# A vision block with attention and sixteen experts: front and attention rewritten, with q/k split by TensorE and ScalarE and the routing later in the order

## The chip, the core and the metric

The kernel runs on one core of a Trainium2 chip. The metric is the device time of one execution in microseconds (us). Three executions of the kernel before took 260.73, 261.83 and 262.22 us, median 261.83. Engines carry the names of the profile: PE is TensorE, DVE is VectorE, ACT is ScalarE, POOL is GpSimd, SP is SyncE, which here only issues DMAs.

## The reference

Four images of 3x112x112 become 196 tokens of width 192 each. Then three parts follow:

- **Tokens.** Input and weight are quantised to 255 levels by their own maximum, multiplied, and a bias is added: `h`.
- **Attention.** `h + attn(layernorm(h))`, 12 heads of width 16, with biases on q, k, v and on the output.
- **Experts.** `h + x + moe(x)` with `x = layernorm(h)`: a router picks the top 2 of 16 experts, and expert e computes `gelu(x @ W1[e] + b1[e]) @ W2[e] + b2[e]`, weighted by its softmax probability.

Everything must agree with float32 closely enough that the same two experts are chosen for each token. This is why q and k are not simply rounded to bf16: each value is split into three bf16 parts, whose sum is the float32 value. The score matmul then contracts over stacked parts.

## The kernel before

**Stages.** The *front* loads the input and weights, quantises, and computes `h` for all images. The *attention* runs over images b = 0 to 3 and heads s = 0 to 11. The *routing* of each image ends in four indirect DMAs that scatter token rows into the experts' slots (L521). The *experts* follow, 16 of them, each with 24 matmuls of W1 (L1229), 6 GELUs (L662) and 12 matmuls of W2 (L1243). A *tail* gathers the results and writes them.

**The order.** `schedule()` (L72) writes out one list of work items by hand; every engine walks the same list and executes its own share of each item, so an item's place in the list is its place in every queue, including SP's and POOL's. The items of image b are:

- A1: transpose of the normalised tokens; A2q and A2k (L1068): the q and k projections in float32; A3: the v projection.
- B (12 per image, L1084): scores of two heads for one half of the queries, for their maximum only, which DVE reduces (L831). N (L1101): the maxima are transposed and written as two bf16 rows to `mxp`.
- C (12 per image, L1107): transposed scores of a head, from which the maxima are subtracted by a matmul with `pick` (L1120); ACT takes the exponential (L619). Two PSUM banks alternate, so C of step n waits for the exponential of step n-2.
- values (L1039): for each group of four heads, probabilities times v, in banks 4 and 5 in turn; ACT copies the group out (L565).
- D1, D2, D3: division by the sums, transposes, output projection. DVE adds it to `h` (L859) and computes the moments. The inverse root is a first guess and three Newton steps: 11 small instructions on DVE (L421 to L738), or 14 on POOL for images 0 and 1. L (L742) normalises.
- E1, E2, G, E3: transpose, router logits, the choice of two experts (`choose`, L756, 13 small DVE instructions up to the mask), ranks within the experts, and the slots (`place`, L789).

**The split of q and k** (L600 to L612, L426). ACT copies a projection out of PSUM twice per half, once as float32 with its bias, once as the bf16 first part. Three subtractions over 96x392 elements then give the other parts. POOL does these for q and k of all images, save k of image 0 (DVE). SP writes the parts to DRAM (L337) and reads them back (L344) as stacks `qst` and `kst`, 9 DMAs per image; B of the image waits for all of them (L1088).

**Other work on POOL.** Zero fills of the unused partitions 96 to 127 of ten tiles (L446 to L460), among them `room`, which also holds the stacks; the constant `pick` (L463); the output bias added to `h` (L479); a copy of the normalised rows and the sum `base` (L502, L504); the scatter DMAs.

**Fill work.** `stay_awake` (L1006) issues matmuls whose result nobody reads; their counts are in `AWAKE` (L50), `AWAKE_MAXIMA` (one before each B of image 0), `AWAKE_TOKENS` (16) and `AWAKE_COUNTS` (26).

**Weights of the experts.** SP issues the loads of experts 0 to 7 beside the C items (L352), in the same queue as the parts' stores and the stacks' loads, and the others while the experts run.

## Time and profile before

| | us |
|---|---|
| median of three runs | 261.83 |
| time of the profiled execution | 262.13 |
| its span, first to last instruction | 260.3 |
| PE busy | 205.8 (79%) |
| DVE busy | 131.1 (50%) |
| POOL busy | 102.1 (39%) |
| ACT busy | 86.1 (33%) |

The span is cut by what happens in it: the first B of image 0 starts at 45.92 us, its first C at 61.80, the last head's values at 131.56, the scatter of the last image at 152.82, and the first expert at 162.30. The shares of busy time are averages over these stages, which have different limits, so the rows below are read stage by stage. The granted clock of PE is given as a share of full speed: 1.00 is 2.4 GHz and 0.50 is 1.2 GHz.

### The profile page before, as it was taken

The page shows a single profiled execution, that of the slowest core. Times are in us where ns is not written, and L with a number is a line of the kernel's source. Part 1 is how long each engine was busy: PE and PEld are TensorE (multiplying, and loading weights), DVE is VectorE, ACT ScalarE, POOL GpSimd, SP SyncE. Part 2 cuts the span into 40 slices and gives each one's busy share as a digit, 9 for nine tenths or more (in the row PEclk, how much of TensorE's full clock was granted, in tenths as well). Part 3 has the DMA queues.
Part 4 walks back from the last instruction along what each step waited for, and adds up shares of the span by engine and source line. Part 5 has one row for each costly group of instructions (what it writes and reads, how often), then busy time and mean ns, then how long its engine had stood idle before and what let it go on. Part 6 is the DMA issues. An engine that isn't in the chain of part 4 may idle for free.

```text
span 260.3 us, 4356 instructions
## 1 busy us (share of the span) xinstructions
PE 205.8 (79%) x1539; PEld 166.9 (64%) x1544; DVE 131.1 (50%) x387; ACT 86.1 (33%) x223; POOL 102.1 (39%) x141
## 2 busy tenths in 40 slices
PE   0049668689999969775889974999999999999940
PEld 0025446368767647454546431999999999999930
DVE  0879899856538467767353530181221221252145
ACT  2003224024663533543120210335445345345400
POOL 8963166335630230466314241017766632112100
PEclk9999999679999999999557998699999999999996
DMA  7990017631596999998401004418999997300063
GB/s 181 268 261 4 1 42 180 135 62 36 124 257 137 254 255 299 300 248 241 137 2 47 1 26 120 148 30 272 293 285 238 262 250 228 122 15 25 25 182 98
DMA packets 27149, 39.65 MB, mean 152 GB/s; under 512 B 8159, under 2 KB 20982, under 8 KB 27126
## 3 DMA queue, kind: packets, MB, share of 16 engines
q1 hardware_dynamic: 20566, 33.25, 48.3%
q10 hardware_dynamic: 4256, 3.30, 5.2%
q0 software_dynamic: 2304, 2.80, 3.8%
q8 instruction: 13, 0.21, 0.4%
q14 instruction: 10, 0.08, 0.1%
HBM read 30.15 MB, written 10.40 MB: 156 GB/s over the span
## 4 chain that ended last, share of the span: by engine, by line
PE 55%; DVE 28%; DMA 7%; issue 5%; POOL 3%; SPq 0%; ACT 0%; POOLq 0%; DVEq 0%
PE ps L1229 17%; PE ps L1243 11%; DVE mx L831 4%; PE ps L1052 4%; PE ps L1009 4%; DVE xn L742 3%; PE ps L1098 3%; DMA con<-consts 3%; PE ps L1074 2%; PE ps L1148 2%; DVE ltb L683 2%; PE ps L1117 2%; DMA h<-halves_out 2%; DVE stats L726 2%; PE ps L1120 2%
## 5 line engine op out<-in xcount | busy, mean ns | idle before, releaser
L662 ACT ACTIVATE room<-ps,ring 128x128 f32<-128x128 f32 x96 | 35.3, 368 | 53.2 <-PE ps L1229 48.0
L1229 PE MATMUL ps<-room,ring 96*128 96x128 f32 x384 | 48.0, 284 | 0.6 <-DVE room L883 0.6
L1229 PEld LDWEIGHTS ps<-room,ring 96*128 96x128 f32 x384 | 47.2, 200 | 1.2 <-issue 1.2
L1243 PE MATMUL ps<-ring,room 128*128 128x192 f32 x192 | 33.9, 326 | 0.0
L528 POOL DMA_INDIRECT halves_out<-room x15 | 14.7, 978 | 46.5 <-DVE room L980 45.6
L1009 PE MATMUL ps<-con,wtq 128*128 128x512 bf16 x107 | 28.6, 398 | 5.1 <-DVE mx L831 2.3
L831 DVE TENSOR_REDUCE mx<-ps 98x2 f32<-98x392 f32 x48 | 25.0, 561 | 12.1 <-PE ps L1098 11.8
L1243 PEld LDWEIGHTS ps<-ring,room 128*128 128x128 f32 x192 | 30.9, 190 | 0.0
L883 DVE COPY room<-ps 96x256 f32<-96x256 f32 x16 | 6.7, 419 | 40.0 <-PE ps L1190 40.0
L1009 PEld LDWEIGHTS ps<-con,wtq 128*128 128x128 bf16 x112 | 11.2, 102 | 16.4 <-DVE mx L831 3.3
L1117 PE MATMUL ps<-room 128*98 128x196 bf16 x96 | 20.7, 260 | 0.9 <-ACT x_sb L619 0.7
L521 POOL DMA_INDIRECT slots<-rows,slotu x16 | 15.6, 978 | 14.1 <-DVE slotu L801 7.7
L1120 PE MATMUL ps<-mxp,xq 128*98 128x196 bf16 x96 | 20.2, 255 | 0.0
L938 DVE TENSOR_TENSOR room<-ps,ringb 128x192 f32<-128x192 f32 x16 | 5.7, 357 | 24.0 <-PE ps L1243 24.0
L537 POOL DMA_INDIRECT slots<-rows,room x16 | 15.5, 968 | 5.1 <-issue 5.1
L1098 PE MATMUL ps<-room 128*98 128x196 bf16 x96 | 15.6, 266 | 1.4 <-DVE mx L831 0.6
L1117 PEld LDWEIGHTS ps<-room 128*98 128x98 bf16 x96 | 12.3, 128 | 4.3 <-issue 1.9
L428 POOL TENSOR_TENSOR parts_room<-qk_room,parts_room 96x392 bf16<-96x392 f32 x7 | 6.6, 936 | 21.4 <-ACT parts_room L609 21.4
L619 ACT ACTIVATE x_sb<-ps 98x392 f32<-98x392 f32 x24 | 11.8, 497 | 9.3 <-PE ps L1120 9.1
L619 ACT ACTIVATE prob_more<-ps 98x392 f32<-98x392 f32 x24 | 11.8, 497 | 9.2 <-PE ps L1120 9.0
L1074 PE MATMUL ps<-xnT,wqkv_sb 128*96 128x196 f32 x64 | 12.9, 354 | 2.0 <-DVE vaug L820 1.8
L1098 PEld LDWEIGHTS ps<-room 128*98 128x98 bf16 x96 | 9.8, 129 | 7.0 <-DVE mx L831 3.5
(191 smaller groups left out, 318.5 us busy)
## 6 DMA issues: line engine op xcount, KB each, us to landing
ring<-w SPq DMA_DIRECT2D x17, 579.0 KB, 9.6
ring<-w SPq DMA_DIRECT2D x17, 576.0 KB, 9.3
room<-parts_out SPq DMA_DIRECT2D x28, 73.5 KB, 2.8
parts_out<-parts_room SPq DMA_DIRECT2D x8, 220.5 KB, 3.4
ringb<-b SPq DMA_DIRECT2D x17, 96.0 KB, 11.6
slots<-padrow ACTq DMA_DIRECT2D x4, 388.0 KB, 9.8
halves_out<-padrow SPq DMA_DIRECT2D x1, 1176.0 KB
slots<-padrow ACTq DMA_DIRECT2D x1, 1164.0 KB, 11.6
```

What stands on the lines that cost most here:

```text
L521: nc.gpsimd.indirect_dma_start(slots, bass.IndirectOffsetOnAxis(slotu[:, b, k, i:i + 1], axis=0), rows[k][:, 2 * b + i, :], None, bounds_c ...
L537: nc.gpsimd.indirect_dma_start(slots, bass.IndirectOffsetOnAxis(extra_slot[:, k, e:e + 1], axis=0), rows[k][:, e, :], None, bounds_check=( ...
L619: nc.scalar.activation(prob(n)[0:TP, :, :], ps[0:TP, 2 + n % 2, 0:2 * NQ].rearrange("p (k n) -> p k n", k=2), ACT.Exp, scale=HD ** -0.5).t ...
L662: nc.scalar.activation(hT[:, m, :], ps[:, (FC * e + m) % 4, 0:CAP], ACT.Gelu, bias=ring2[:, e % RING, FC * D + m:FC * D + m + 1]).then_inc ...
L831: V.tensor_reduce(mx[:, i // 6, 2 * (i % 6):2 * (i % 6) + 2], ps[0:TP, n % 2, 0:2 * NQ].rearrange("p (h n) -> p h n", h=2), AX, ALU.max).t ...
L1009: mm(ps[:, bank, :], wtq[:, 0, 0:P], con[:, 0:256].bitcast(BF16), start=True, stop=True)
L1074: last = mm(ps[0:KC, bank, NQ * g:NQ * (g + 1)], wqkv_sb[:, k, at + KC * g:at + KC * (g + 1)], xnT[:, k, :], start=(k == 0), stop=(k == 1))
L1098: last = mm(ps[0:TP, n % 2, NQ * j:NQ * (j + 1)], qst[:, b % 3, hd, TP * qt:TP * (qt + 1)], kst[:, b % 3, hd, :], start=True, stop=True)
L1117: mm(ps[0:TP, 2 + n % 2, NQ * kt:NQ * (kt + 1)], kst[:, b % 3, s, TP * kt:TP * (kt + 1)], qst[:, b % 3, s, :], start=True, stop=False)
L1120: last = mm(ps[0:TP, 2 + n % 2, NQ * kt:NQ * (kt + 1)], pick[:, s, :], mxp[:, b % 2, :], start=False, stop=True)
L1229: last = mm(ps[:, (FC * e + m) % 4, 0:CAP], ring1[:, r, FF * k + P * m:FF * k + P * (m + 1)], xsT[:, side(e), k, :], start=(k == 0), stop= ...
L1243: last = mm(ps[:, 4 + side(e), 0:D], hT[:, m, :], ring2[:, r, D * m:D * (m + 1)], start=(m == 0), stop=(m == FC - 1))
```

## The change

It does the following.

- **Split.** A2 (one item for q and k together) computes three tiles of 128 rows in two PSUM banks. ACT copies each bank as bf16 part 0; new items S1 and S2 multiply the part just taken by minus the identity and accumulate it onto the bank, so that the rest stays there, and ACT copies the rest as the next part. Six ACT copies and four bf16 matmuls per image take the place of eight ACT copies and six subtractions. Each part is stored by its own DMA (3 per image instead of 2) and the stacks are read by 12 DMAs of 16 partitions instead of 9 of 16 to 48.
- **Biases** of q, k, v and output stand in row 96 of the weight tiles, against a row of ones in the activations; weights are loaded with all 128 rows, so these tiles need no fill. The score and value matmuls now contract over 96 and 98 rows, and `room`, `x_sb` and others are no longer filled.
- **POOL** keeps four short fills, the scatter DMAs, and one `pow` per image and layernorm, which replaces the inverse root on both engines. `pick`, the copy of rows, `ltb` and the v copy go to ACT; `base` goes to DVE beside experts 8 to 11.
- **DVE** interleaves moments and normalisation of the images in the front; `choose` uses the instructions for the 8 largest and their indices.
- **Order.** B of the next image is spread one per step; N moves from step 6 to the end of the stage; E1 of an image comes at the end of the stage of its D3, before the next image's C, and E2, E3 in the stage after; for image 2, E1, E2 and E3 move behind the last C and lie among D1, D2, D3 and L of image 3.
- **Banks.** Single pieces rotate over banks 5, 6, 7 (before: 6, 7); values use bank 4 alone, so each group waits until ACT has copied the last one. The `pick` matmul is one of 392 columns instead of two of 196.
- **Fill counts** change: 6 and 30 for `AWAKE_TOKENS` and `AWAKE_COUNTS`, none beside B, others as shown.

```diff
-STACK = (((0, 1, 0), (1, 1, 0), (2, 1, 0), (3, 1, 1), (4, 1, 1), (5, 1, 2)),
-         ((0, 3, 0), (3, 2, 0), (5, 1, 0)))
+STACK = (((0, 1, 2), (3, 4), (5,)), ((0, 3, 5), (1, 4), (2,)))
...
-AWAKE = {("A1", 0): 2, ("A3", 0): 4, ("A1", 1): 2, ("A3", 1): 8,
-         ("D1", 3): 2, ("D2", 3): 3, ("D3", 3): 22, ("E1", 3): 3, ("E2", 3): 12}
-AWAKE_MAXIMA = (1, 0, 0, 0)
-AWAKE_TOKENS = 16
-AWAKE_COUNTS = 26
+AWAKE = {("A1", 0): 2, ("A3", 1): 4, ("S2", 1): 6,
+         ("D1", 3): 4, ("D2", 3): 4, ("D3", 3): 14, ("E1", 3): 3, ("E2", 3): 10}
+AWAKE_TOKENS = 6
+AWAKE_COUNTS = 30
...
+    order = [(kind, 0, 0) for kind in ("A1", "A2", "A3", "S1", "S2")]
+    order += [(kind, 1, 0) for kind in ("A1", "A2", "A3", "S1", "S2")]
+    beside = {0: ("A1", 2), 2: ("A2", 2), 4: ("A3", 2), 6: ("S1", 2), 8: ("S2", 2)}
+    for s in range(H):
+        order.append(("B", 0, s))
+        if s in beside:
+            order.append((*beside[s], 0))
+    order.append(("N", 0, 0))
+    counts = (2, 1, 1, 1, 1, 1, 1, 1, 1, 1, 1, 0)
+    for b in range(IMG):
+        beside = {0: [("E2", b - 2)], 1: [("G", b - 2)], 4: [("D1", b - 1), ("E3", b - 2)], 6: [("D2", b - 1)],
+                  8: [("D3", b - 1)], 9: [("L", b - 1)], 11: [("N", b + 1), ("E1", b - 1)]}
         if b == 0:
-            beside.update({0: [("A1", 3)], 2: [("A2q", 3)], 4: [("A2k", 3)]})
+            beside = {1: [("A1", 3)], 3: [("A2", 3)], 5: [("S1", 3)], 7: [("S2", 3)], 11: [("N", 1), ("R", 3)]}
+        if b == 1:
+            beside[3] = [("A3", 3)]
+        if b == IMG - 1:
+            beside[11] = []
+        done = 0
...
+            order.append(("C", b, s))
+            if b + 1 < IMG:
+                order += [("B", b + 1, done + i) for i in range(counts[s])]
+                done += counts[s]
             order += [(kind, c, 0) for kind, c in beside.get(s, []) if 0 <= c < IMG]
...
+    last, late = IMG - 1, IMG - 2
+    order += [("E1", late, 0), ("D1", last, 0), ("E2", late, 0), ("G", late, 0), ("D2", last, 0), ("D3", last, 0),
+              ("E3", late, 0), ("L", last, 0), ("E1", last, 0), ("E2", last, 0), ("G", last, 0), ("E3", last, 0)]
...
+            def store_parts(b):
+
+                for p in range(PARTS):
+                    sp.wait_ge(part_ready, 2 * PARTS * b + 2 * p + 2)
+                    sp.dma_start(parts_out[b, p].rearrange("(t p) n -> p t n", p=P),
+                                 parts[:, p, :].rearrange("p (t n) -> p t n", t=TILES)).then_inc(part_stored[p], 16)
+
+            def load_stacks(b):
+
+                for p in range(PARTS):
+                    sp.wait_ge(part_stored[p], 16 * (b + 1))
+                    for i, stack in ((0, qst), (1, kst)):
+                        for row in STACK[i][p]:
+                            sp.dma_start(stack[HD * row:HD * (row + 1), b % 3, :, :],
+                                         parts_out[b, p, D * i:D * (i + 1), :].rearrange("(f h) n -> f h n", h=H)
+                                         ).then_inc(stack_in, 16)
...
+                if kind == "S2":
+                    store_parts(b)
+                if kind == "S2" and b < 3:
+                    load_stacks(b)
+                if kind == "R":
                     sp.wait_ge(st_done, H * (b - 2))
...
-            nc.gpsimd.memset(room[KC:P, :], 0.0).then_inc(padded, 1)
...
-            pool.wait_ge(tok_done, IMG)
-            nc.gpsimd.tensor_tensor(pick, ident[:, 0:H].unsqueeze(2).to_broadcast([P, H, TP]),
-                                    ident[:, LOW:LOW + H].unsqueeze(2).to_broadcast([P, H, TP]),
-                                    ALU.add).then_inc(pick_ready, 1)
...
+            def root(tiles, count):
+
+                pool.wait_ge(var_ready, count)
+                some = slice(tiles[0], tiles[-1] + 1)
+                nc.gpsimd.tensor_tensor(rstd[:, some], var[:, some], power[:, some], ALU.pow).then_inc(rstd_ready, 1)
...
-                if kind == "A2k":
-                    for i in range(2):
-                        if b or i == 0:
-                            pool.wait_ge(whole_ready[i], b + 1)
-                            split(nc.gpsimd, i, link)
...
-                    nc.gpsimd.tensor_copy(rows[1][:, 2 * b:2 * b + 2, 0:D],
-                                          rows[0][:, 2 * b:2 * b + 2, 0:D]).then_inc(rows_ready, 1)
-                    nc.gpsimd.tensor_tensor(base[:, 2 * b:2 * b + 2, :], h[:, 2 * b:2 * b + 2, :],
-                                            rows[0][:, 2 * b:2 * b + 2, 0:D], ALU.add).then_inc(base_ready, 1)
+                if kind == "D3":
+                    root(range(2 * b, 2 * b + 2), IMG + b + 1)
...
+            nc.scalar.copy(ltb[:, :], con[0:TP, C_LT:C_LT + TP]).then_inc(ltb_ready, 1)
+            nc.scalar.activation(minus[:, :], ident, ACT.Copy, scale=-1.0).then_inc(minus_ready, 1)
+            nc.scalar.copy(pick, con[:, C_PICK:C_PICK + H].unsqueeze(2).to_broadcast([P, H, TP])).then_inc(pick_ready, 1)
...
+            def take_parts(b, p):
+
+                for i, (at, width) in enumerate(((0, XW), (XW, YW))):
+                    if p == 0:
+                        computed(act, "A2", b, i)
+                        if b:
+                            for q in range(PARTS):
+                                act.wait_ge(part_stored[q], 16 * b)
+                    else:
+                        act.wait_ge(rest_ready, 2 * (PARTS - 1) * b + 2 * (p - 1) + i + 1)
+                    nc.scalar.copy(parts[:, p, at:at + width],
+                                   ps[:, bank_of("A2", b, i), 0:width]).then_inc(part_ready, 1)
+                    if p == PARTS - 1:
+                        act.wait_ge(part_ready, 2 * PARTS * b + 2 * p + i + 1)
+                        act.sem_inc(freed_by("A2", b, i), 1)
...
+                if kind in ("A2", "S1", "S2"):
+                    take_parts(b, ("A2", "S1", "S2").index(kind))
...
+                    nc.scalar.copy(vaug[:, b % 3, :, :, 0:HD],
+                                   ps[0:TP, bank_of(kind, b), 0:2 * D].rearrange("p (t h d) -> p t h d", t=2, h=H)
+                                   ).then_inc(freed_by(kind, b), 1)
...
+                    nc.scalar.copy(rows[1][:, 2 * b:2 * b + 2, 0:D], rows[0][:, 2 * b:2 * b + 2, 0:D]
+                                   ).then_inc(rows_ready, 1)
...
+                link(last)
+                some = slice(tiles[0], tiles[-1] + 1)
+                V.tensor_scalar(var[:, some], mv[:, some, 1], EPS, None, ALU.add).then_inc(var_ready, 1)
...
-                V.tensor_reduce(second[:, :], others[:, :, :], AX, ALU.max).then_inc(second_known, 1)
-                dve.wait_ge(second_known, b + 1)
-                link(V.tensor_tensor(second_sel[:, :, :], others[:, :, :], over_experts(second[:, :]), ALU.is_ge))
...
+                for t in range(2):
+                    last = V.max(best[:, t, :], logits[:, t, :])
+                link(last)
+                for t in range(2):
+                    last = V.max_index(best_at[:, t, :], best[:, t, :], logits[:, t, :])
+                link(last)
+                link(V.tensor_tensor(oh[:, :, t2, :],
+                                     con[0:TP, C_EXPERT:C_EXPERT + NE].unsqueeze(1).unsqueeze(1)
+                                     .to_broadcast([TP, 2, 2, NE]),
+                                     best_at[:, :, 0:2].rearrange("p t k -> p k t").unsqueeze(3)
+                                     .to_broadcast([TP, 2, 2, NE]), ALU.is_equal))
                 if b:
                     dve.wait_ge(acc_ready, b)
                 V.tensor_tensor(maskb[:, :, :], oh[:, 0, t2, :], oh[:, 1, t2, :], ALU.add).then_inc(mask_ready, 1)
+                V.tensor_tensor(lg[:, :, :], logits, over_experts(best[:, :, 0]),
+                                ALU.subtract).then_inc(freed_by("E2", b), 1)
+                V.tensor_tensor(second[:, :], best[:, :, 1], best[:, :, 0], ALU.subtract).then_inc(second_known, 1)
...
+            for b in range(IMG):
                 embed(b)
-            dve.wait_ge(h_ready, IMG)
-            layernorm(range(2, 4), xn1, xn1_ready)
-            dve.wait_ge(whole_ready[1], 1)
-            split(V, 1, link)
+                if b:
+                    first_norm(b - 1)
+                dve.wait_ge(h_ready, b + 1)
+                moments(range(2 * b, 2 * b + 2))
+            first_norm(IMG - 1)
...
+                if LAST - 3 - IMG <= e < LAST - 3:
+                    two = slice(2 * (e - LAST + 3 + IMG), 2 * (e - LAST + 3 + IMG) + 2)
+                    V.tensor_tensor(base[:, two, :], h[:, two, :], rows[0][:, two, 0:D],
+                                    ALU.add).then_inc(base_ready, 1)
...
+            pe.wait_ge(padded, 4)
+            pe.wait_ge(minus_ready, 1)
+            pe.wait_ge(ltb_ready, 1)
...
-                    if group >= 2:
-                        pe.wait_ge(oT_ready, group - 1)
+                    if group:
+                        pe.wait_ge(oT_ready, group)
...
+                if kind == "A2":
+                    read_out(pe, "A1", b)
+                    for i, tiles in ((0, (0, 1)), (1, (2,))):
+                        bank_is_free(pe, kind, b, i)
+                        for n, tile in enumerate(tiles):
+                            for k in range(2):
+                                last = mm(ps[:, bank_of(kind, b, i), NQ * n:NQ * (n + 1)],
+                                          wqkv_sb[:, k, P * tile:P * (tile + 1)], xnT[:, k, :],
+                                          start=(n == 0 and k == 0), stop=False, skip_group_check=True)
+                        last.then_inc(misc_ready, 1)
+                if kind in ("S1", "S2"):
+
+                    p = ("S1", "S2").index(kind)
+                    for i, (at, width) in enumerate(((0, XW), (XW, YW))):
+                        pe.wait_ge(part_ready, 2 * PARTS * b + 2 * p + i + 1)
+                        mm(ps[:, bank_of("A2", b, i), 0:width], minus[:, :], parts[:, p, at:at + width],
+                           start=False, stop=(p == 1), skip_group_check=True).then_inc(rest_ready, 1)
...
-                    stay_awake(AWAKE_MAXIMA[b], n % 2)
...
-                           start=True, stop=False)
-                        last = mm(ps[0:TP, 2 + n % 2, NQ * kt:NQ * (kt + 1)], pick[:, s, :], mxp[:, b % 2, :],
-                                  start=False, stop=True)
+                           start=(kt == 0), stop=False, skip_group_check=True)
+                    last = mm(ps[0:TP, 2 + n % 2, 0:2 * NQ].rearrange("p (k n) -> p k n", k=2), pick[:, s, :],
+                              mxp[:, b % 2, :].unsqueeze(1).to_broadcast([P, 2, NQ]),
+                              start=False, stop=True, skip_group_check=True)
...
+    def padded(m, bias=0.0):
+        rows = np.zeros((P, 2, m.shape[1]), np.float32)
+        rows[0:KC] = chunks(m)
+        rows[KC, 0] = bias
+        return rows
```

## Rows read from the trace of the kernel before

**Rows 1.** Windows: length, busy (count) of PE, PEld, DVE, ACT, POOL; clock, DMA, GB/s

```profile
0.00:15.54 15.54, 0.00 (x1) 0.03 (x1) 8.31 (x6) 1.49 (x2) 14.75 (x18) 1.00 0.94 231
15.54:28.39 12.85, 10.09 (x45) 5.40 (x45) 11.02 (x36) 2.49 (x4) 3.60 (x6) 1.00 0.33 82
28.39:45.92 17.53, 13.25 (x71) 9.66 (x73) 16.56 (x46) 6.39 (x18) 9.38 (x10) 1.00 0.38 87
45.92:61.80 15.88, 12.44 (x66) 9.16 (x68) 9.78 (x17) 2.94 (x9) 4.82 (x6) 0.79 0.42 91
61.80:76.25 14.45, 13.50 (x135) 10.34 (x133) 7.45 (x16) 9.26 (x24) 9.19 (x10) 1.00 0.58 132
76.25:91.06 14.81, 14.31 (x150) 10.65 (x148) 9.81 (x24) 6.81 (x17) 1.70 (x9) 1.00 0.82 210
91.06:108.50 17.44, 14.24 (x154) 10.27 (x153) 12.55 (x40) 7.53 (x20) 4.83 (x21) 1.00 1.02 286
108.50:131.56 23.06, 15.41 (x140) 11.05 (x140) 14.15 (x67) 8.12 (x22) 12.06 (x19) 0.81 0.75 202
131.56:152.82 21.26, 18.91 (x101) 10.79 (x104) 10.48 (x54) 3.37 (x8) 5.98 (x11) 0.80 0.05 15
...
162.30:260.30 98.00, 87.96 (x660) 87.17 (x660) 30.56 (x84) 37.69 (x103) 31.92 (x33) 0.95 0.60 166
```

**Rows 2.** Timeline, first 23 us: start, us, engine, line, tile

```profile
7.08 5.97 POOL L455 MEMSET room<- 32x7056 f32 x1
7.42 5.70 DVE L683 CAST ltb<-con 98x98 bf16<-98x98 f32 x1 [6.07 <-DMA con<-consts]
...
21.97 0.61 DVE L719 SCALAR_TENSOR_TENSOR h<-ps,sc,rowb 98x384 f32<-98x384 f32 x1
```

**Rows 3.** DMA issues: KB each, median us to landing

```profile
room<-parts_out SPq DMA_DIRECT2D x28, 73.5 KB, 2.8
...
wt_sb<-wtok SPq DMA_DIRECT2D x1, 144.0 KB, 6.8
```

**Rows 4.** Timeline: small instructions of the inverse root on DVE and POOL, and normalise

```profile
23.55 2.07 DVE L421 TENSOR_SCALAR nw<-mv 98x2 f32<-98x2 f32 x1
...
27.61 0.67 DVE L742 TENSOR_SCALAR xn<-h,mv,rstd 98x192 f32<-98x192 f32 x2
...
89.28 0.19 POOL L492 TENSOR_TENSOR nw<-rstd 98x2 f32<-98x2 f32 x1
```

**Rows 5.** Timeline: splitting and reading back image 0

```profile
31.50 0.41 ACT L609 ACTIVATE parts_room<-ps,qkb_sb 96x196 bf16<-96x196 f32 x1
...
32.61 0.95 POOL L428 TENSOR_TENSOR parts_room<-qk_room,parts_room 96x392 bf16<-96x392 f32 x1 [3.18 <-ACT parts_room L609]
...
38.52 4.50 SPq L344 DMA_DIRECT2D room<-parts_out  x9
```

**Rows 6.** Chain that ended last: start, us, what

```profile
62.50 2.08 DVE mx L831 x4
...
68.33 1.33 PE ps L1074 x8
69.66 0.08 PE ps L1117
...
70.00 0.47 PE ps L1052 x8
...
162.30 5.31 PE ps L1229 x24
```

**Rows 7.** Waits of PE: total us, times, longest

```profile
PE ps L1155 <- DVE rows L742: 7.7, 3, 4.1
```

**Rows 8.** Timeline of the last image's routing

```profile
147.28 0.19 DVE L760 TENSOR_REDUCE top<-ps 98x2 f32<-98x32 f32 x1 [2.20 <-PE ps L1162]
...
149.75 0.19 DVE L780 TENSOR_TENSOR maskb<-oh 98x32 bf16<-98x32 f32 x1
...
154.11 0.96 POOL L521 DMA_INDIRECT slots<-rows,slotu  x1 [0.30 <-issue]
```

343 lines of the change are left out of this document (105 added, 238 removed).

## The prediction

> **What bounds the kernel now.** I read the windows by stage first [rows 1], then the chain that ended last, and in each stage the wait that ends last. From 162.30 us on, the experts and the tail take 98 us, with PE busy for 87.96 of them. The change leaves this stretch alone, so all it can do is make it start earlier. Ahead of it every stage has another limit. In the front DVE is busy for 8.31 of 15.54 us, 11.02 of 12.85 and 16.56 of 17.53, much of that not work: a cast of 98x98 elements takes 5.70 us and ends as a fill on POOL does [rows 2], and an add over two elements per partition takes 2.07 us [rows 4]. From 61.80 to 131.56 PE leads: it is busy 13.50 of 14.45 us, 14.31 of 14.81, 14.24 of 17.44 and 15.41 of 23.06, the last at a mean clock of 0.81. The sum of PE's work did not grow in the last two; they are long because of waits for L [rows 7] and of the clock.
>
> **Front to the first h.** The cast goes to ACT and the long fill is gone. DVE then waits for the token weights, issued at 1.18 and landed 6.8 later, at 8.0 [rows 3], instead of going on at 13.1: 5.1 us. The padding DMAs start about 1.4 us sooner, since ACT has three loads fewer to issue, and share the queues with the input; I take 0.2 off. `h` of image 0 starts at 17.1 instead of 21.97.
>
> **To the normalised tokens.** From h to the end of L742 it was 6.3 us (21.97 to 28.28) [rows 2, 4]. Now: h 0.6, moments 0.95, the variance 0.2, two hand-overs 0.2, pow, normalise 0.67, with the next h beside it. No row shows pow. The nearest below is POOL's product on the same shape, 0.19 [rows 4], the nearest above its subtraction over 392 elements, 0.95 [rows 5]; pow is a longer function on the small shape, so I take 0.5, nearer the first. Sum 3.1: tokens at 20.2, against 28.3.
>
> **Split and stacks.** Transpose, copy and A2's first tiles take 0.5, 0.5 and 1.33 (8 pieces like [rows 6]), so part 0 can be taken from 22.9. An ACT copy of 196 columns takes 0.41 [rows 5], of 392 about 0.5. A3 lies before S1 on PE (1.3), so S1 starts at 24.8 and part 2 is ready at 27.1. POOL's three subtractions at 0.95 for each of q and k [rows 5] are gone. SP then issues the last store (0.4) and 12 loads at 4.50/9 = 0.5 each [rows 5], to 33.5; the last lands about 3 later (2.8 as a median [rows 3], 3.4 before the first B). B starts at **36.5** instead of 45.92: **-9.4**. Image 1 has to come through ACT, which waits until image 0's parts are stored; its stacks land near 45, ahead of its first B near 48. A second price for the 12 loads: if they did not overlap at all, 12 x 2.8 = 34 us. Nine were issued in 4.50 and B began 3.4 after the last, so they do overlap here. The Trainium skill (SBUF — State Buffer, "Can I just issue two DMAs to hit both halves?") says that two transfers on different partitions serialise; by that rule more and narrower loads speak against this change.
>
> **B of image 0.** It took 15.88 us at a mean clock of 0.79 [rows 1]: (1 - 0.79) x 15.88 / 0.5 = 6.7 us of it at 0.50. Twelve maxima at 0.52 (4 in 2.08 [rows 6]) are 6.3; A1, A2, A3 of image 2 on PE are 0.4, 2.0, 1.3, half of it beside the maxima; N and its two DVE rows add 1.3. At full clock this is 9.5, wholly at 1.2 GHz about 13. The fill before each B is gone and PE idles some 2 us before the first one, so I take 11.0: **-4.9**. First C at 47.5.
>
> **The four stages of C.** A C costs 4 x 0.085 = 0.34 (one of four is the 0.08 of [rows 6]), values 2 x 0.47 per four heads, a B 0.17, a projection 1.33 [rows 6].
> - Stage 0: C 4.1, B 2.1, values 1.9, A1, A2 and S of image 3 2.9, N 0.3, so 11.3. B one per step takes away the waits for pairs of maxima (2.08 and others in the chain [rows 6]). But N now stands last, and the next C waits for it: 0.3 + 0.8 + hand-overs. I take 13.2 (was 14.45).
> - Stages 1 and 2: C, B, values 9.0, D of an image 2.4, E1 0.4, N 0.3, and 1.3 for A3 or 1.0 for E2 and E3: 13.2. On top come N 0.8 and E1, which stands three heads behind D3 while its tokens need moments, pow and L with two maxima between: 3.5 us against 2.3 of PE's work, 1.2, and small waits 0.6. So 15.8 (was 14.81), slower. In stage 2 pow stands in POOL's queue behind the four scatters of image 0, 4 x 1.27 (0.96 each and 0.30 between [rows 8]); they begin some 4.5 after step 4 and end about 1 us after the variance is there: 16.8 (was 17.44).
> - Stage 3: C 4.1, values 2.8, D 2.4, E2 and E3 1.0: 10.3, and about 2.5 of waits: 12.8 (was 23.06). Three waits for L, 7.7 in sum [rows 7], two of them here, leave this place, with the fall of the clock that followed the longest (4.1), and E1 to E3 of image 2 move behind.
>
> Together 58.6 against 69.8: **-11.2**. Cost at nothing: the copies of v and rows on ACT (5 ACT-us per stage are free: busy 9.26, 6.81, 7.53, 8.12 [rows 1]; without this cover 0.5 each); the single bank of values, since the copy out starts with the wait that ends C (0.1 to 0.3 per group if ACT is late); the broadcast `pick` matmul saves at most one weight load each; `base` on DVE beside the experts, where DVE is busy 30.56 of 98 [rows 1].
>
> **After the last C.** Before: 21.26 us at clock 0.80 [rows 1]. At full clock now: values 0.94 and the wait for the one bank 0.35; D1 with DVE's division 2.1; fill, E2 of image 2 and D2 2.0; D3 1.3; h, moments, pow 2.4; fourteen fills (3.0) delay E3 of image 2, whose slots (1.6) lie before L on DVE: 3.1; L to the logits 2.7; choice 1.4 instead of 2.65 (147.28 to 149.94 [rows 8]); ranks, slots, hand-over 2.8. Sum 19.1: **-2.2**. No row shows the two new DVE instructions. Four at 0.19 [rows 8] are the low end, four at 0.5 the high one; I take 0.25, because the operands are as small. The scatters of image 2 (5.1) end some 1.5 us before those of image 3 can start.
>
> **The sum.** 9.4 + 4.9 + 11.2 + 2.2 = 27.7. The profiled execution took 262.13, 0.3 above the median of the three, so it stands for them. 262.1 - 27.7 = **234.4**. A measurement here tells about 0.5% (1.3 us) from no change.
>
> **Rivals.**
> - *The clock holds after the last C and into the experts* (chance 0.13). The first expert's W1 takes 5.31 us [rows 6], twice what full clock would make it, after 3 us without work; 30 fills instead of 26 shorten that gap by 0.9. With this and stage B at 9.5: 234.4 - 2.6 - 1.5 - 2 = 228. For it: fewer long waits. Against: the same 8 us of scatter and load.
> - *The ends of the stages cost more* (0.20). N and E1 at step 11, pow behind the scatters at 0.95 or more, ACT late for exponentials because of part copies: 2.5 us in each of four stages, 244.
> - *PE falls to 1.2 GHz for most of the attention* (0.04, the side slower than before). Fill is removed beside B and PE starts that stage after a pause. In the present trace the mean clock is 0.79, 0.81 and 0.80 in three windows [rows 1], and it went to 0.50 there after PE had been without work for 2 to 4 us (4.1 the longest [rows 7]). The Trainium skill (TensorE: Matmul & The Clock Gate, "What's actually happening") says that the gate follows how busy PE has recently been; by that rule removing fill speaks against the change. PE's work from first to last C is 47.6 us at full clock. At half, the excess is up to 47.6 less some 8 of waits, 274. It turns the sign where over 28 of the 48 are at 1.2 GHz. Against: three stages at clock 1.00 without fill [rows 1].
> - *Stack loads in single file* (0.02): first B 28 us later, and each image 34 us behind the last: over 275.
> - *The front gains nothing*, because input or weights land later (0.02): 244.
>
> **Numbers.** The forecast and its near variants have 0.59 and their own range 229 to 241 (pow 0.2 to 1.0 at four places on the path, B's stage 9.5 to 13, stages 1 to 3 by 1 each). Low 225 takes in the first rival, high 249 the second and half of what lies beyond. Faster 0.94, same 0.01, slower 0.05.
>
> **What would show it.** Right: first B near 36.5, first C near 47.5, last values near 106, scatter near 125, then 107.5 to the end of the span as before; the cast off DVE's path; B's stage with DVE first and no waits on POOL later than 0.5. Wrong: a clock of 0.50 over a C stage, PE idle in front of the first C of a stage by more than 3 us, POOL's pow over 1 us, a first B after 42, or loads of weights for expert 0 landing after the tokens.

## The result and the profile after

The changed kernel takes 251.79 us, the median of ten runs (246.04 to 254.6), beside 261.56 for the kernel before on the same chip. Some executions of each kernel are in a slower state, and the ratios here compare only the others: 0.948 (95% interval 0.942 to 0.954), faster by 5%. The forecast was 234.4, range 225 to 249. The direction was right, the size was not: 10 us were gained by the medians, and 14 by the profiled executions (262.13 to 247.9, span 246.1), where 27.7 were forecast. The windows below are of that one execution, 3.9 us under the median. Their clock is part of the spread: the run of 246.04 us had a mean granted clock of 0.909, that of 254.6 us one of 0.872.

The windows of the changed kernel (from the fourth on they begin at: first B, first C of each of the four stages, last C, first scatter of image 3, first expert). They are cut as [rows 1] but for one place: the fourth C stage ends there at the last head's values, and here 0.1 us ahead of the last C. Columns as there: length, busy time of PE, PEld, DVE, ACT, POOL with counts, granted clock, DMA share, GB/s.

```profile
0.00:9.72 9.72, 0.00 (x0) 0.03 (x1) 2.61 (x5) 1.83 (x4) 4.17 (x15) 1.00 0.81 239
9.72:19.36 9.64, 8.87 (x36) 5.51 (x36) 7.80 (x27) 3.68 (x6) 0.73 (x1) 1.00 1.06 246
19.36:35.22 15.86, 13.29 (x67) 10.57 (x68) 5.73 (x23) 6.47 (x16) 2.08 (x3) 0.89 0.42 101
35.22:45.91 10.69, 8.35 (x56) 6.13 (x54) 6.99 (x14) 3.28 (x8) 0.00 (x0) 0.93 0.84 149
45.91:62.02 16.11, 14.62 (x114) 10.95 (x114) 7.35 (x14) 8.88 (x21) 0.00 (x0) 0.84 0.92 208
62.02:77.97 15.95, 14.19 (x140) 10.24 (x140) 10.36 (x26) 7.72 (x19) 0.69 (x1) 1.00 0.97 221
77.97:98.83 20.86, 18.44 (x146) 13.12 (x146) 13.35 (x46) 7.99 (x22) 5.20 (x7) 0.75 0.73 223
98.83:115.60 16.77, 16.63 (x112) 10.67 (x112) 5.47 (x29) 6.65 (x18) 4.34 (x6) 0.59 0.46 131
115.60:140.06 24.46, 18.53 (x119) 11.25 (x114) 10.38 (x56) 5.57 (x15) 6.15 (x10) 0.86 0.13 42
140.06:149.30 9.24, 5.91 (x27) 2.52 (x27) 0.42 (x1) 0.00 (x0) 3.85 (x4) 1.00 0.32 83
149.30:246.10 96.80, 87.21 (x660) 86.41 (x660) 32.40 (x88) 37.45 (x103) 32.09 (x33) 0.96 0.58 168
```

Read it against the forecast, term by term, in us. The last head's values begin at 117.15 in the changed kernel, and the table counts to there, as [rows 1] and the forecast do:

| stretch | before | forecast | after | after less forecast |
|---|---|---|---|---|
| start to first B | 45.92 | 36.5 | 35.22 | -1.3 |
| B of image 0 | 15.88 | 11.0 | 10.69 | -0.3 |
| four C stages, to the last values | 69.76 | 58.6 | 71.24 | +12.6 |
| last values to scatter of image 3 | 21.26 | 19.1 | 22.91 | +3.8 |
| from there to the end | 107.5 | 107.5 | 106.04 | -1.5 |

The rows of after sum to 13.4 more than forecast, the 13.5 by which 247.9 missed 234.4. The front and B's stage gave what was promised. The C stages are 1.5 us longer than before where 11.2 were to be gained, and the stretch behind them is longer too. The forecast had taken all four stages at full clock. The clock column has 0.84, 0.75 and 0.59 for three of them, and 0.86 for the stretch behind.

Finer windows of the same kernel, put round the places where the granted clock was 0.50:

```profile
45.91:51.00 5.09, 5.09 (x27) 4.55 (x28) 2.17 (x4) 2.21 (x5) 0.00 (x0) 0.50 0.75 163
75.50:77.97 2.47, 0.71 (x7) 0.48 (x6) 1.84 (x5) 1.16 (x4) 0.00 (x0) 1.00 1.05 260
78.70:88.70 10.00, 10.00 (x65) 7.24 (x67) 6.58 (x26) 2.86 (x9) 0.43 (x2) 0.50 0.87 287
98.83:112.60 13.77, 13.63 (x83) 8.66 (x84) 4.05 (x24) 5.25 (x15) 2.43 (x4) 0.51 0.45 130
129.80:136.70 6.90, 6.58 (x24) 3.81 (x26) 1.86 (x13) 2.70 (x6) 4.34 (x6) 0.51 0.15 44
```

PE worked 0.71 of 2.47 us up to 77.97, at full clock, and then ten us at 1.2 GHz without a gap. The other stretches begin in the same way, at the N of image 0, behind the N of image 3, and behind the wait for the last tokens. Columns for the waits of PE: what it waited for, us in total, times, the longest.

```profile
PE ps L1053 <- DVE mx L774: 4.4, 4, 1.9
PE ps L1065 <- DVE mxp L785: 2.6, 4, 0.8
PE ps L1104 <- DVE rows L703: 2.2, 1, 2.2
PE ps L1097 <- ACT oTT L595: 1.0, 1, 1.0
```

The first two rows are the change's new stage ends: N stands last, waits for the last maxima, and the next C waits for N. In the kernel before, work stood behind N, for image 0 two projections of image 2, and the first C waited for nothing:

```profile
59.00 0.33 PE L1105 MATMUL ps<-con,mx 98*12 98x98 f32 x2 [0.75 <-DVE mx L831]
59.17 1.49 PE L1074 MATMUL ps<-xnT,wqkv_sb 128*96 128x196 f32 x8
60.50 1.46 PE L1081 MATMUL ps<-wqkv_sb,xnT 128*98 128x192 f32 x8
61.80 0.25 PE L1117 MATMUL ps<-room 128*98 128x196 bf16 x1
```

The longest of the new waits in the timeline (start, us, engine, line, tile; in brackets the idle time ahead and its releaser):

```profile
94.63 0.96 POOL L474 DMA_INDIRECT slots<-rows,slotu  x1 [0.30 <-issue]
...
94.75 0.17 DVE L699 TENSOR_SCALAR var<-mv 98x2 f32<-98x2 f32 x1
...
95.62 0.72 POOL L444 TENSOR_TENSOR rstd<-var,power 98x2 f32<-98x2 f32 x1
...
96.38 0.67 DVE L703 TENSOR_SCALAR rows<-h,mv,rstd 98x192 f32<-98x192 f32 x2 [0.99 <-POOL rstd L444]
96.97 0.55 DVE L774 TENSOR_REDUCE mx<-ps 98x2 f32<-98x392 f32 x1
97.67 0.33 PE L1053 MATMUL ps<-con,mx 98*12 98x98 f32 x2 [1.93 <-DVE mx L774]
...
98.83 0.46 PE L1065 MATMUL ps<-room 96*98 96x196 bf16 x2 [0.49 <-DVE mxp L785]
99.08 0.53 PE L1068 MATMUL ps<-mxp,pick_room 128*98 128x392 bf16 x1
```

The last maxima of B stand on VectorE behind the tokens of L, these behind the power, and this behind the fourth scatter of image 0: the variance was ready at 94.92, the power ran at 95.62. The broadcast `pick` matmul behind the pause is stamped 0.53 where 0.33 is usual, and the granted clock is 0.50 from there on.

So there are two theories. **The clock**: the new pauses are short, but they drop PE to half clock, and that is the 16 us of the third and fourth row. **The order**: the waits themselves, and what they queue behind, are the 16 us, and the clock only goes with them. Fill matmuls in a pause tell these apart: they keep the clock, and change no wait.

### The profile page after: what moved, and what is told of

Read it like the earlier page. It is cut to its first block, busy times and chain, and to the rows that moved or that the text cites. A ratio compares the mean times of both kernels' runs of the same rounds, so it can differ in the third digit from the quotient of the medians.

```text
span 246.1 us, 4097 instructions
## 1 busy us (share of the span) xinstructions
PE 206.0 (84%) x1463; PEld 167.4 (68%) x1467; DVE 102.9 (42%) x328; ACT 89.5 (36%) x226; POOL 59.3 (24%) x80
## 4 chain that ended last, share of the span: by engine, by line
PE 70%; DVE 11%; DMA 7%; issue 5%; POOL 3%; ACT 3%; SPq 1%; POOLq 0%; ACTq 0%; DVEq 0%
PE ps L1178 17%; PE ps L1192 12%; PE ps L951 5%; PE ps L1017 4%; PE ps L1065 4%; PE ps L995 4%; PE ps L1068 3%; PE ps L1046 3%; DMA wt_sb<-wtok 2%; DVE mx L774 2%; POOL slots L474 2%; PE ps L1031 2%; PE ps L955 2%; PE ps L1111 2%; PE ps L1097 2%
## 5 line engine op out<-in xcount | busy, mean ns | idle before, releaser
L1178 PE MATMUL ps<-room,ring 96*128 96x128 f32 x384 | 47.3, 282 | 0.6 <-DVE room L820 0.6
L1178 PEld LDWEIGHTS ps<-room,ring 96*128 96x128 f32 x384 | 46.5, 198 | 1.0 <-issue 1.0
L774 DVE TENSOR_REDUCE mx<-ps 98x2 f32<-98x392 f32 x48 | 26.1, 564 | 27.2 <-PE ps L1046 27.1
L444 POOL TENSOR_TENSOR rstd<-var,power 98x2 f32<-98x2 f32 x8 | 5.6, 704 | 77.8 <-DVE var L699 77.8
L951 PE MATMUL ps<-con 128*128 128x512 bf16 x79 | 21.0, 412 | 2.0 <-DVE room L827 1.6
L1065 PE MATMUL ps<-room 96*98 96x196 bf16 x96 | 19.8, 296 | 2.9 <-DVE mxp L785 2.6
L1068 PE MATMUL ps<-mxp,pick_room 128*98 128x392 bf16 x48 | 19.5, 406 | 0.0
L1046 PE MATMUL ps<-room 96*98 96x196 bf16 x96 | 18.0, 283 | 0.8 <-DVE mx L774 0.4
L1046 PEld LDWEIGHTS ps<-room 96*98 96x98 bf16 x96 | 11.0, 138 | 9.3 <-DVE mx L774 4.8
L1065 PEld LDWEIGHTS ps<-room 96*98 96x98 bf16 x96 | 12.0, 151 | 7.2 <-DVE mxp L785 3.7
L585 ACT ACTIVATE prob_more<-ps 98x392 f32<-98x392 f32 x24 | 12.0, 498 | 12.7 <-PE ps L1068 12.6
L951 PEld LDWEIGHTS ps<-con 128*128 128x128 bf16 x83 | 8.6, 106 | 10.8 <-issue 2.5
L554 ACT CAST parts<-ps 128x392 bf16<-128x392 f32 (+1 forms) x24 | 9.3, 406 | 11.3 <-PE ps L1017 8.8
## 6 DMA issues: line engine op xcount, KB each, us to landing
slots<-padrow ACTq DMA_DIRECT2D x1, 1164.0 KB, 13.4
```

The costliest lines, as they stand in the source:

```text
L585: nc.scalar.activation(prob(n), ps[0:TP, 2 + n % 2, 0:2 * NQ].rearrange("p (k n) -> p k n", k=2), ACT.Exp, scale=HD ** -0.5).then_inc(exp_ ...
L774: V.tensor_reduce(mx[:, i // 6, 2 * (i % 6):2 * (i % 6) + 2], ps[0:TP, n % 2, 0:2 * NQ].rearrange("p (h n) -> p h n", h=2), AX, ALU.max).t ...
L951: mm(ps[:, bank, :], con[:, 0:64].bitcast(BF16), con[:, 0:256].bitcast(BF16), start=True, stop=True)
L1046: last = mm(ps[0:TP, n % 2, NQ * j:NQ * (j + 1)], qst[:, b % 3, hd, TP * qt:TP * (qt + 1)], kst[:, b % 3, hd, :], start=True, stop=True)
L1065: mm(ps[0:TP, 2 + n % 2, NQ * kt:NQ * (kt + 1)], kst[:, b % 3, s, TP * kt:TP * (kt + 1)], qst[:, b % 3, s, :], start=(kt == 0), stop=False ...
L1068: last = mm(ps[0:TP, 2 + n % 2, 0:2 * NQ].rearrange("p (k n) -> p k n", k=2), pick[:, s, :], mxp[:, b % 2, :].unsqueeze(1).to_broadcast([P ...
```

## The experiments

All edits are against the changed kernel unless said. Times are medians of all executions; "stages" are the four C stages, 0 to 3, from the first C of one to that of the next, and the last one to the last C. Stages, waits and clocks are of one profiled execution.

**1 to 4. One suspect each.** Fill at the stage ends:

```diff
+         ("N", 0): 4, ("N", 1): 4, ("N", 2): 4, ("N", 3): 4,
...
+AWAKE_MAXIMA = 4
...
                 if kind == "N":
+                    stay_awake(AWAKE_MAXIMA, bank)
                     pe.wait_ge(mx_ready, H * (b + 1))
```

> The changed kernel with four fill matmuls (512 columns each) ahead of every N, in N's own bank, and four behind it, ahead of the first C of the next stage; nothing else. In the changed kernel's profile the granted clock falls to 0.50 three times for 6 to 14 us, each time just behind the pause at which N waits for the last maxima, and the four C stages take 69.7 us where 58.6 were forecast. THE CLOCK (my first theory: the pauses at the stage ends cost the clock, and the clock costs the time): stages 0, 2 and 3 come to a granted clock of 0.95 or more, the C stages sum to 60 to 63 us, fill included, and the kernel takes 241 to 245 us (ratio to the kernel before 0.92 to 0.935). THE WAITS (rival: the waits of the order make the stages long, whatever the clock): the stages stay within 1 us of 16.1, 16.0, 20.9 and 16.8, and with 8 fills at each of four ends the kernel takes 252 to 255. A third way: the fill keeps the clock behind the stage ends, but another stretch loses it instead; then the mean clock stays at 0.88 to 0.91 and the time at 248 to 253.

Measured 240.86 (before on this chip 261.48; ratio 0.930, 0.924 to 0.935). Stages 14.25, 16.08, 18.00 and 18.58. Three are at clock 1.00, 1.00 and 0.99. The fourth is not, and the stretch behind it is no shorter:

```profile
92.12 0.34 PE L1055 MATMUL ps<-con,mx 98*12 98x98 f32 x2 [1.92 <-DVE mx L776]
```

Four fills of 0.21 did not cover the wait at its start, and stage 3 ran at a mean of 0.55 (18.42 of 18.58 us busy). The clock theory holds for stages 0 and 2: 4.7 us gained there with more work on PE and nothing moved. The sum, 66.9, missed the expected 60 to 63 by stage 3 alone.

N moved back:

```diff
-    counts = (2, 1, 1, 1, 1, 1, 1, 1, 1, 1, 1, 0)
+    counts = (2, 2, 2, 2, 2, 2, 0, 0, 0, 0, 0, 0)
...
-                  6: [("D2", b - 1)], 11: [("N", b + 1), ("E1", b - 1)]
+                  6: [("N", b + 1), ("D2", b - 1)], 11: [("E1", b - 1)]
```

> The changed kernel with the score pairs B two to a step, as in the kernel before (counts 2,2,2,2,2,2), and N at step 6 of each stage in place of step 11, so that no C waits for maxima at a stage's start; E1 stays at step 11. THE CLOCK: the pause at the stage end shrinks to that of E1 alone, so that the clock falls less often; 243 to 248 us. THE WAITS: the stage ends lose 4 x 2 us of waits at any clock; 243 to 246, and the stages at clock 1.00 too (stage 1, 15.95) shorten by 1.5 to 2. THE PAIRS DOUBLE UP (rival): two B to a step make PE wait for the maxima of DVE within the steps and leave the second half of the stage thin, as in the kernel before, where stage 3 was at 0.81: 250 or more. If stage 1, which is at full clock, does not shorten, the placing of N costs only by the clock.

246.76, ratio 0.953 (0.947 to 0.960): no difference from the change that can be told, though stages 0 and 2 fell to 14.88 (0.89) and 18.50 (1.00). Stage 1, at full clock in both, did not shorten (16.44 for 15.95): PE waits 0.32 us for maxima at N and 1.14 for the tokens of L at its end. In stage 2 it waits 0.74 and 1.12 for maxima within the steps. Stage 3 ran at 0.61, behind a wait of 1.58 for the tokens of L. The pause only moved.

Scatters behind the power (`scatter(b)` is the three waits and four scatters that stood under E3):

```diff
                 if kind == "D3":
                     root(range(2 * b, 2 * b + 2), IMG + b + 1)
+                    if b in (1, 2):
+                        scatter(b - 1)
                 if kind == "E3":
...
+                    if b >= 2:
+                        scatter(b)
```

> The changed kernel with the four scatters of images 0 and 1 issued on GpSimd behind the next image's power, where they stood ahead of it; the sums of the masks stay. In stage 2 of the changed kernel the power of image 1 waited 0.87 us behind scatters, VectorE waited 0.99 us for it, and N followed late. THE WAITS: stage 2 shortens by 1 to 2 us and its pause before N from 1.8 to under 1: 248 to 251. THE CLOCK: the same wait, gone, also spares stage 3 its 13.6 us at clock 0.50 (half of which is loss): 243 to 246. NEITHER: N's wait is that for B's last maxima, which are late for the sake of the maxima before them; the time stays at 251 to 252.

247.97, ratio 0.947 (0.935 to 0.959): the same as the change. The wait ahead of N fell from 1.93 to 1.28, stage 2 from 20.86 to 20.24, and stage 3 was at 0.50 for 6 us in place of 14 (14.00 in all). That is the size of one profile; the ten runs of the change spread over more than it.

E2 behind D2, in the stretch behind the last C:

```diff
-  ("D1", last, 0), ("E2", late, 0), ("G", late, 0), ("D2", last, 0), ("D3", last, 0),
+  ("D1", last, 0), ("D2", last, 0), ("E2", late, 0), ("G", late, 0), ("D3", last, 0),
```

> The changed kernel with E2 and G of image 2 behind D2 of image 3, no longer ahead of it; nothing else. ScalarE's copy of the turned values (oTT) stands behind the exponentials of E2 and G in its queue, and waited 1.2 us for VectorE's choice of experts; after it PE pauses 2.2 us and the clock falls to 0.50 for 7 us. THE WAITS: D3 of image 3 comes 1.2 us earlier, and the stretch behind the last C takes 23 us in place of 24.5: 250 to 251. THE CLOCK: it stays at 1.00 here as well, the ten fills behind E2 of image 3 take 2.1 in place of 3.8, and the stretch takes 19 to 21: 246 to 248. NOTHING: D3 waits elsewhere: 251 to 252.

248.08, ratio 0.955 (0.944 to 0.966): as a whole not to be told from the change. From the last C to the scatter of image 3 it took 22.3 us (116.32 to 138.60) in place of 24.5, between the first two readings.

**5 to 8. Sizes and sums.** All at once: fill behind N as in the first run and ahead of it as below, the scatters behind the power as in the third. The steps of a stage and the order behind the last C are given in short (`E1.2` is E1 of image 2):

```diff
+AWAKE_MAXIMA = (4, 4, 6, 6)
-  {0: E2, 1: G, 4: D1 E3, 6: D2, 8: D3, 9: L, 11: N E1}
+  {0: E1, 2: E2 G, 4: D1, 5: E3, 6: D2, 8: D3, 11: N L}
-  E1.2 D1.3 E2.2 G.2 D2.3 D3.3 E3.2 L.3 E1.3 E2.3 G.3 E3.3
+  E1.2 D1.3 D2.3 E2.2 G.2 D3.3 L.3 E1.3 E3.2 E2.3 G.3 E3.3
-  ("D3", 3): 14
+  ("D3", 3): 18
```

> Everything that the first four runs speak for, in one kernel: fill ahead of N (4, 4, 6 and 6) and behind it (4 each); the scatters of images 0 and 1 behind the next power; and three moves of their own: the second norm (L) behind N on VectorE, so that no maxima queue behind the wait for the power; E1, E2 and E3 one stage later (steps 0, 2 and 5); behind the last C, E2 of image 2 behind D2 of image 3, L and E1 of image 3 ahead of the places of image 2, 18 fills for 14. If both the clock and the waits count: stages of 13.2 to 14.5, 15 to 16, 16 to 17.5 and 13 to 14, clock 0.95 or more in all four, 31 us or less from the last C to the first expert where it was 33.6: 230 to 234 us. If clock alone counts and the moves nothing: 234 to 238. If stage 3 falls to 0.50 again in spite of the fill, the clock there is lost to something other than the pause ahead of N: 238 or more.

239.43, 1.4 us under fill alone (240.86, on another chip). Its time is that of the last reading, but not for the reason given there, since stage 3 kept its clock. Stages 14.25, 15.81, 22.18 and 13.48: the loss had gone from stage 3 to stage 2, at 0.77. Its timeline shows a wait that I had built myself:

```profile
82.97 0.15 DVE L740 TENSOR_TENSOR second<-best 98x2 f32<-98x2 f32 x1
83.09 0.23 ACT L612 ACTIVATE lexp<-lg 98x32 f32<-98x32 f32 x1 [2.22 <-DVE lg L738]
83.23 0.19 ACT L615 ACTIVATE second_exp<-second 98x2 f32<-98x2 f32 x1
83.32 0.48 ACT L593 ACTIVATE x_sb<-ps 98x392 f32<-98x392 f32 x1
...
83.70 0.31 ACT L526 COPY oT<-ps 128x196 f32<-128x196 f32 x1
...
84.06 0.94 PE L1090 MATMUL ps<-con,oT 128*98 128x128 f32 x5 [1.27 <-ACT oT L526]
```

ScalarE's exponential of the logits waits 2.22 us for VectorE's choice, and the next softmax exponential and the copy of the values wait in line behind it. PE then has nothing for 1.27 us, and works at 0.50 from 84 to 94.

Twelve fills ahead of N of image 3 (the rest as in the first run):

```diff
-AWAKE_MAXIMA = 4
+AWAKE_MAXIMA = (4, 4, 4, 12)
```

> The first run (fill at the stage ends) with 12 fills in place of 4 ahead of N of image 3, where PE still paused 1.92 us and stage 3 then ran 18.58 us at a granted clock of 0.55; nothing else. THE CLOCK: stage 3 takes 13 to 14 us at 0.95 or more, the stretch behind it is as long as before that, and the kernel comes to 235 to 238 from 240.9. THE WAITS: the eight more fills hide in the pause of 1.92 and stage 3 stays at 18 to 19: 240 to 242. THE CLOCK IS LOST LATER: stage 3 gains but the stretch behind it, which lost its clock at 127 in all five kernels, falls sooner: 238 to 241.

241.48 (ratio 0.924, 0.919 to 0.929). Its windows of stage 3 and from the last C to the first expert:

```profile
95.64:107.84 12.20, 11.31 (x115) 6.94 (x113) 5.55 (x30) 6.83 (x18) 2.90 (x5) 1.00 0.66 183
107.84:144.77 36.93, 27.32 (x140) 15.58 (x140) 10.63 (x57) 5.45 (x15) 11.47 (x16) 0.82 0.18 54
```

Eight more fills took 6.4 us off stage 3 (18.58 to 12.20), nothing else being changed: this is the clearest pair. The whole kernel gained nothing (241.48 for 240.86), as "the waits" had it, but what happened is the third reading: the clock fell at 112, 125 and 146, behind pauses of 0.89 (the copy of the values) and 1.06, of 2.19 (tokens of L), and of 2.77 (the slots' load). From the last C to the first expert 3.4 us were given back, and 1.6 in the experts. Another 1.7 went in B's stage, which took 11.99 at 0.86 here and 10.31 at 1.00 in the first run, with the same instructions.

The changed kernel once more, with no edit:

> The changed kernel itself, unedited, on the chip on which this group of kernels runs, so that they have it beside them: 247 to 253 us, and stages of 16.1, 16.0, 20.9 and 16.8 at clocks of 0.84, 1.00, 0.75 and 0.60 within 1 us where the pauses set them. If the stages' times scatter by more than 2 us between two profiles of the same kernel, readings of one profile (as those of the first four runs) are worth less than I take them for.

248.5, and the same ratio as at first (0.948, 0.942 to 0.954). Its first three stages repeated within 0.2 us: 15.98, 15.96, 20.99, with clocks of 0.84, 1.00 and 0.75, and 1.28 and 2.02 us ahead of the last two N's. Stage 3 did not: it took 18.49 at 0.54, where the first profile had 16.77 at 0.59. So the pauses belong to the program, but how long the clock stays down behind them differs from run to run, here by 1.6 us; gains of that size in one profile say little.

By pairs, N at step 7, else as the fifth run, fill at N of image 0 alone:

```diff
-    counts = (2, 1, 1, 1, 1, 1, 1, 1, 1, 1, 1, 0)
+    counts = (2, 2, 2, 2, 2, 2, 0, 0, 0, 0, 0, 0)
-AWAKE_MAXIMA = (4, 4, 6, 6)
+AWAKE_MAXIMA = (4, 0, 0, 0)
-  6: D2, 8: D3, 11: N L
+  6: D2, 7: N, 8: D3, 10: L
```

> As the run with everything together, but B by pairs in the first six steps and N at step 7 of each stage, as near to the kernel before as it goes with E1, E2 and E3 at steps 0, 2 and 5; the stage ends then have no wait for maxima, and no fill but for the four ahead of and the four behind N of image 0. With N moved alone the mean clock of stages 1 and 2 was 1.00 with no fill. If the pauses at the stage ends are what costs the clock, all four stages come to 0.95 or more without their fill, at 13 to 16.5 us: 230 to 234. If B by pairs makes PE wait for maxima within the steps (stage 2 had 14.8 us of work in 18.5): 234 to 238. If stages 3 or 2 fall to 0.50 without any pause over 1 us, the theory of the pauses is wrong.

238.33 (ratio 0.898, 0.892 to 0.904). Stages 0 and 1 took 13.74 and 14.27 at clock 1.00, with fill only ahead of the first C; the end between them has no N to wait for. Stages 2 and 3 fell to 0.82 and 0.80 behind waits of 1.78 us (maxima, late behind the choice) and 1.62 (the copy of the values again). Both drops had a pause ahead, as the theory wants.

**9 to 11. The wait found, and the kernel before.** The gates' exponentials moved to G, G moved to step 4, and the places of image 2 ahead of L of image 3 (`gates(b)` is the last three instructions of VectorE's `choose(b)`):

```diff
-                if kind == "E2":
+                if kind == "G":
                     read_out(act, "E2", b)
                     nc.scalar.activation(lexp[:, :, :], lg[:, :, :], ACT.Exp).then_inc(lexp_ready, 1)
-                if kind == "G":
                     act.wait_ge(second_known, b + 1)
...
+                if kind == "G":
+                    gates(b)
...
-  2: E2 G, 4: D1
+  2: E2, 4: G D1
-  D1.3 D2.3 E2.2 G.2 D3.3 L.3 E1.3 E3.2 E2.3
+  D1.3 E2.2 D2.3 G.2 D3.3 E3.2 L.3 E1.3 E2.3
-  ("D3", 3): 18
+  ("L", 3): 18
```

> The run with everything together, with two edits. ScalarE's two exponentials of the gates, and VectorE's three instructions behind them, stand at step 4 of a stage, behind the copy of the values, no longer with the choice of experts at step 2: in that run PE waited 1.27 and 1.62 us for ScalarE's copy of the values (oT), which stood behind exponentials that waited for VectorE, and stage 2 then ran 22.2 us at clock 0.77. Behind the last C, the places of image 2 stand ahead of L of image 3, and the 18 fills behind them: GpSimd issues its scatters 3 us earlier, and was the last engine there (scatters from 129.05 to 140.2, back to back but for two sums). THE CLOCK AND THE QUEUE: stage 2 takes 16 to 18 at 0.95 or more, and the stretch from the last C to the first expert 29 instead of 31.6: 230 to 234. If only the tail gains: 236 to 238. If another pause takes the place of the one for oT, 238 or more.

231.56 (before 260.82; ratio 0.899, 0.891 to 0.908). Stages 14.24, 15.81, 17.03 and 12.39, all at clock 1.00, sum 59.5, and 27.90 from last C to first expert. The first reading was right in time and stage 2, and the stretch behind came out 1.1 better than the 29 expected.

The same two edits on the run by pairs:

> The same two edits on the run with B by pairs and N at step 7, where the waits were 1.78 us for maxima at 83.7 in stage 2 and 1.62 for oT in stage 3, and both stages fell to clock 0.50 for 5 to 6 us. If the gates held up VectorE's maxima there too: stages 2 and 3 at 16 to 17.5 and 14 to 15, 229 to 233. If the maxima of the pairs make the wait in stage 2: it stays at 19 to 20 and 0.8; 232 to 236.

228.46 (ratio 0.883, 0.873 to 0.893); 13.74, 14.28, 15.59 and 12.70, all at 1.00, sum 56.3. Stages 2 and 3 came out shorter than either reading.

The kernel before, with fill in its own pauses:

```diff
-         ("A3", 1): 8,
+         ("A3", 1): 13, ("A1", 2): 9,
...
                 if kind == "E1":
+                    if b == 2:
+                        stay_awake(18, bank)
```

> The kernel before with fill in its own three longest pauses and nothing else: 13 fills in place of 8 behind A3 of image 1, 9 behind A1 of image 2 in the stage of B (where PE waited 2.0 us for maxima and ran 7 us at 0.50), and 18 ahead of E1 of image 2 in stage 3 (where it waited 4.15 us and ran 17 us at 0.50). It says how much of the kernel before's time was the clock too. THE CLOCK: 5 to 7 us of loss at 0.50 in stage 3 and 2 in the stage of B go, 253 to 256; the change is then worth, clock against clock (240.9 and less for the changed kernel with its fill), 13 to 15 us. THE WAITS: 260 to 263, and half a clock costs the kernel before nothing because PE is not its bound.

258.36 beside 260.82, ratio 1.003 (0.997 to 1.010): no difference can be told, so "253 to 256" missed. In the profile the clock does come back: B's stage 13.35 us at 1.00 (was 15.67 at 0.78), first expert at 156.95 for 162.30, and the profiled run took 257.0. The experts lost some of their clock instead (0.93).

**12 to 14. The error by itself.** The changed kernel's own order, with fill in nearly all its pauses (`AWAKE_MAXIMA` ahead of N, `AWAKE_ROWS` ahead of E1):

```diff
-         ("S2", 1): 6,
+         ("S2", 1): 12, ("N", 0): 4, ("N", 1): 4, ("N", 2): 4, ("N", 3): 4,
+AWAKE_MAXIMA = (4, 4, 4, 12)
+AWAKE_ROWS = (0, 0, 8, 9)
```

> The changed kernel in its own order, nothing moved, with fill in every pause of PE over 0.5 us but those at the values: 6 more ahead of the first B, 4, 4, 4 and 12 ahead of N and 4 behind each, 8 ahead of E1 of image 2 and 9 ahead of E1 of image 3. It asks what the prediction took as given: the same work at full clock. THE CLOCK WAS THE ERROR: C stages as the filled kernels had them at clock 1.00, 14.2, 16.1, 17.9 and 12.2, sum 60.4 (forecast 58.6, measured in the changed kernel 69.7); 20 to 22 us from the last C to the scatter's issue (forecast 19.1, measured 24.5); 234 to 237 us. THE ORDER WAS THE ERROR: the run with more moved came to 231.6 by its moves, and this one stays at 239 to 241, as the two with fill alone. If the fill ahead of E1 of image 3 delays work, the tail takes 24 or more at full clock.

237.97 (before 260.93; ratio 0.922, 0.911 to 0.934), profiled execution 238.0. The time lies between the two readings. The stages are those of "the clock", to 0.1 us. They and the stretch to the first expert:

```profile
45.99:60.24 14.25, 13.80 (x122) 9.54 (x122) 7.28 (x14) 8.76 (x21) 0.00 (x0) 1.00 0.65 177
60.24:76.33 16.09, 15.71 (x149) 11.04 (x150) 10.35 (x26) 7.27 (x17) 0.69 (x1) 1.00 0.92 202
76.33:94.22 17.89, 17.36 (x163) 11.42 (x163) 12.83 (x46) 7.77 (x20) 5.25 (x7) 1.00 1.01 279
94.22:106.40 12.18, 11.29 (x114) 6.93 (x112) 5.54 (x30) 6.83 (x18) 2.89 (x5) 1.00 0.86 230
106.40:138.51 32.11, 24.88 (x157) 13.73 (x157) 10.76 (x57) 5.45 (x15) 11.46 (x16) 0.99 0.21 61
```

The stages sum to 60.4, and to 61.8 if counted to the last values (at 107.83), as in the table. The first scatter of image 3 was at 129.29, so the stretch from there took 21.5. What is left above the forecast's 19.1 is at full clock: that is order, the added fill included.

The scatters put back ahead of the power, on the run with the gates apart:

> The run with the gates apart (231.6 us, all C stages at clock 1.00), with one thing put back: the scatters of images 0 and 1 again ahead of the next image's power on GpSimd, as the change has them. SCATTERS COST (my rival in the prediction priced the power behind scatters as part of 2.5 us a stage): L behind N waits up to 2 us for the power and E1 of the next stage with it, so stages 2 and 3 grow by 1 to 2 us together and may lose their clock; 233 to 236. HIDDEN: with L behind N and fill beside it the power comes in time anyway; 230 to 233, within 1 us of it, and the stages within 0.3.

234.69 (ratio 0.911, 0.901 to 0.922), 3 us more than 231.56, but not where I looked. Stages 2 and 3 were 17.03 and 12.30, within 0.1 of the other. A cost stands behind the last C:

```profile
105.25 0.19 DVE L700 TENSOR_SCALAR var<-mv 98x2 f32<-98x2 f32 x1
...
106.50 0.96 POOL L476 DMA_INDIRECT slots<-rows,slotu  x1 [0.30 <-issue]
...
107.48 0.75 POOL L446 TENSOR_TENSOR rstd<-var,power 98x2 f32<-98x2 f32 x1
...
108.26 0.67 DVE L704 TENSOR_SCALAR rows<-h,mv,rstd 98x192 f32<-98x192 f32 x2 [2.83 <-POOL rstd L446]
109.08 0.70 PE L1110 MATMUL ps<-con,rows 98*96 98x98 f32 x4 [1.42 <-DVE rows L704]
```

The variance of image 2 is ready at 105.44 and waits 2.0 us for two scatters of image 1. E1 of image 2 stalls PE for 1.42, the clock is at 0.50 from 110 to 112, and the stretch to the first expert takes 30.89 for 27.90. The two profiled executions differ by 5.4 us: the other 2.4 are the front, at 0.95 here with the same instructions, and the experts, at 0.96 in place of 0.98.

The pairs with more fill:

```diff
-AWAKE_COUNTS = 30
+AWAKE_COUNTS = 40
-("S2", 1): 6
+("S2", 1): 12
```

> The run with B by pairs and the gates apart (228.5 us; PE at 0.50 only from 131 to 135, behind a pause of 2.6 us for the slots' load ahead of the first expert, and from 220 to 228), with 40 fills in place of 30 ahead of the first expert and 12 in place of 6 ahead of the first B. THE CLOCK: the first expert's W1 takes 2.9 us in place of 4.1, and the stretch of the experts 95.1 in place of 96.5; 226 to 228. HIDDEN OR LATE: the fill ends behind the load's landing and gives back what it gains; 228 to 229.

226.84 (226.25 to 228.07; ratio 0.884, 0.877 to 0.891). The first expert's W1 took 2.92 in place of 4.10, and the experts:

```profile
130.07:224.70 94.63, 85.58 (x660) 84.78 (x660) 32.41 (x88) 37.45 (x103) 32.09 (x33) 0.97 0.58 172
```

This is the best version found: 34 us under the kernel before, and 22 under the change as given (248.5 in its own group).

## Why the prediction was wrong, point by point

**Right: the front.** First B at 35.22 against 36.5, though the one price that no row showed was low: the power took 0.70 on average (0.73 in the front), not 0.5. The tokens still ended at 19.2, before the 20.2 forecast, because h began at 15.87 and not 17.1. SP issued the 12 stack loads in 6.16 us and B began 2.4 later; the single-file rival is out. B's stage took 10.69 against 11.0, which is in part luck: in the run with E2 moved the same instructions took 10.35 at 1.00, and with fill at N they took 10.31 in some kernels and 11.99, at 0.86, in others.

**The step that failed: "three stages at clock 1.00 without fill", carried over to stages with other ends.** The forecast took the full clock for all C stages as a given, from stages of before that had no wait of the kind that the change puts at their end. With the clock held and the order kept, the stages took 61.8 to the last values where 58.6 were forecast, and 71.2 as given: 9.4 of the 12.6 us are the clock, 3.2 the mis-sized waits. I had priced the new waits by their length (0.8 and hand-overs) and not by what follows them. In the first run a wait of 1.92 us cost stage 3 6.4 us more (18.58 against 12.20 with it filled); in the change itself stage 3 took 16.77, and 18.49 when it was run again. I gave the rival of the half clock 0.04 because I made it an affair of most of the attention. It was 28.9 us at 0.50 from first C to last (5.1, 10.0 and 13.8), which cost 9.4 and not half of themselves: the filled kernel has added work, and waits take time at any clock.

The Trainium skill (TensorE: Matmul & The Clock Gate, "What's actually happening") says that the gate follows how busy PE has recently been. The drops looked at here agree: each had a pause of PE at or ahead of it. The return agrees less well, since PE was busy for 13.63 of 13.77 us at 0.51.

**The ends of the stages** (the rival at 0.20, 244) were real and smaller than priced. At full clock, N at step 7 with B by pairs against N at step 11 gives 13.74, 14.28, 15.59, 12.70 against 14.24, 15.81, 17.03, 12.39: 3.2 us, the fill at the ends included (in the two runs with the gates apart). Against the change's own order with fill it is 4.1, with E1 to E3 and L moved as well. The power behind the scatters, priced at 1.0 in stage 2, cost 0.6 there in the change's order, by one profile; with L behind N it cost nothing in the stages and 3 us behind the last C (with the clock lost there).

**After the last values**: 22.9 against 19.1, of which 1.4 are the clock (21.5 with fill) and 2.4 the order. Two parts were in the code and not in my sum. ScalarE's copy of the turned values stood behind exponentials that waited for the choice (PE waited 0.96 for it). And ten fills stand ahead of E3 of image 3, at half clock 0.4 each: the mask was there at 134.5, E3 ran at 136.9. E1 of image 2, which stands ahead of D1, cost nothing in the change, where its tokens were there at 117.3 and it ran at 117.95. Where stage 3 was short it did, since the power then waited for scatters: in the filled kernel it began at 108.17, and the tokens were there only at 109.6. Moving the exponentials and the fills behind D3, with the scatters out of the way, took the stretch to 17.3 (106.48 to 123.76 in the run with the gates apart).

**At nothing, and so it was**: the base on VectorE, the copies on ScalarE in the stages. Not the single bank of values: PE waited 0.89 for its copy once behind the last C, where the sum had 0.35. D1, which reads the copied values, waited 1.27 and 1.62 for the same copy in two kernels whose order made ScalarE late. The choice of experts took 1.2 against 1.4.

**Clock against clock**, the change is worth 19.0 us (238.0 for it with fill, 257.0 for the kernel before with fill, both profiled executions, on two chips), or 20.4 by the medians, where 27.7 were forecast and 13 to 15 expected of that pair. What stays open: why four kernels with the same front ran A2 of image 1 at half clock and the others not, why B's stage ran at 0.86 in three kernels and at 1.00 in others, and how long PE stays at 0.50 once there. The rows account for the 13.5 us by which the profiled execution missed; the other 3.9, up to the median, stay open, but for the lower mean clock of the longer executions.

## What to carry to other kernels

Price a wait on TensorE twice: by its length, and by what the next ten microseconds cost at half clock. Here waits of one or two us at the stage ends took 9.4 of the 11.2 us that the new order was to gain in the C stages. When waits are moved, look at once for where the next pause is; fixing one pause here moved the drop to the next one three times, and only kernels with nearly all of them covered or gone kept all four stages at 1.00. An in-order engine that waits for another's result (the exponential of the logits) delays everything behind it: keep such waits behind the copies that TensorE needs.

## What the runs showed of the hardware

Once at 0.50, PE could be busy for long before the clock came back: it worked 13.63 of 13.77 us at 0.51 in stage 3 of the change, and with the scatters moved the same stage came back after 6. A pause at 60.5 to 62.0 in the same kernel (0.41 and 0.83 us) did not drop the clock at all. So the pauses say where a drop can begin, not whether, nor for how long.

Twelve loads of 16 partitions each do not run one after another here: they were issued in 6.16 us, and B, which waits for all of them, began 2.4 us later, where one takes 2.8 by [rows 3]. The Trainium skill (SBUF — State Buffer, "Can I just issue two DMAs to hit both halves?") says that two concurrent DMAs on different partitions serialise, and gives it as +6% over a single one. By this measurement it doesn't hold for the time from issue to landing of transfers of this size; no run here measures their bandwidth.
